# Layer 3 attention on eight cores: the lower halves of the maxima on GpSimd in place of VectorE

## The chip, the cores and the metric

The kernel runs on the 8 cores of one Trainium2 chip. Each core computes two of the 16 batch elements; the cores run the same program. The metric is the device time of the slowest core in microseconds. Engines: TensorE (PE; PEld is its weight load), VectorE (DVE), ScalarE (ACT), GpSimd (POOL) and SyncE (SP), which issues the DMAs here.

## The reference

A small model of four layers, each a gated cross attention and a gated feed-forward part, on x of 16 x 56 tokens x 128 features, with a context of 16 x 1500 tokens. The change lies in the cross attention of the last layer:

```python
def _L3_xattn_ref(Q, K1, K2, Wq, bq, Wk1, bk1, Wk2, bk2, Wv1, bv1, Wv2, bv2, Wo, bo, g0, beta0, g1, beta1):
    ...
    Qp = Q @ Wq + bq
    K1p = K1 @ Wk1 + bk1
    K2p = K2 @ Wk2 + bk2
    V1p = K1p @ Wv1 + bv1
    V2p = K2p @ Wv2 + bv2
    Q_ = _split_heads(Qp)
    K_ = jnp.concatenate([_split_heads(K1p), _split_heads(K2p)], axis=1)
    V_ = jnp.concatenate([_split_heads(V1p), _split_heads(V2p)], axis=1)
    scores = jnp.einsum('bqd,bkd->bqk', Q_, K_) / np.sqrt(DIM).astype(np.float32)
    A = jax.nn.softmax(scores, axis=1)
    out = Q_ + jnp.einsum('bqk,bkd->bqd', A, V_)
    ...
```

The softmax goes over the queries (axis=1): for each key and head, the maximum and the sum are taken over the 56 queries. There are 16 heads of 8 features, and K1 and K2 are both the context, so each batch element has 3000 keys.

## The kernel before

The loop of `layer3_attention` goes over m = 0 to 47: 2 batch elements x 2 key sets x 12 chunks of 125 keys. The keys of a chunk lie on the partitions, and 16 heads x 56 queries = 896 columns in two banks of PSUM. For each m:

- TensorE computes the scores (L2616) from keys and queries, each laid out as bf16 parts in six products.
- VectorE takes the maximum over the queries (`largest`, L2699) into `top`, 16 float32 numbers a key. Read as bf16, each number is two halves: the upper one is its rounding towards zero. `low` (L2706) overwrites the lower half with the difference between the number and its upper half, so that `top_halves` holds the maximum as two bf16 parts, 32 columns.
- TensorE turns these 32 columns (`turn`, L2624), ScalarE copies the result into `minus_T` (`move_turned`, L2669), and TensorE subtracts the maxima from the scores in PSUM by a matmul with `own_head` (`subtract`, L2632).
- ScalarE takes the exponential (`exp`, L2677). GpSimd adds the two halves of each head's 56 queries (`fold`, L2752), VectorE sums the rest (`total`, L2711) and takes the reciprocal (`invert`, L2717), and GpSimd multiplies the value rows by it (`scale`, L2762). TensorE weighs with them (`weigh`, L2646).

Each engine works its own list in order, written out by hand as a loop with a lag for each step: in iteration m TensorE does subtract(m - 2), scores(m), turn(m - 1), a projection, weigh(m - 8); ScalarE exp(m - 2), move_turned(m - 1) and key copies; VectorE a value copy, largest(m), invert(m - 5), low(m), total(m - 4); GpSimd fold(m - 3), scale(m - 6) and up to two key rests. Semaphores alone join the engines.

The same loop prepares the keys and values of the sets 1 to 3. A key piece goes through a projection (L2400), a copy (L2417) and roundings (L2428) on ScalarE, and two subtractions on GpSimd (`rest_keys`, L2435); `KEYS_AT` puts the projections at m = 0, 1, 2; 6, 8, 10; 12, 14, 16, and the two rests one and three iterations later. SyncE then lays the parts out by DMA (L2444). Value pieces are projected at m = 3, 4, 5; 17, 19, 21; 29, 31, 33 (`VALUES_AT`, L2410) and copied by VectorE one iteration later (L2453). At m = 32 VectorE also extracts the result of the first batch element (L2722 to L2727).

Of the kernel before, what the change touches and what calls it, by code (L numbers as in the profile page):

```python
# [21 lines left out]
ALU = mybir.AluOpType  # L22
# [2449 lines left out]
def layer3_attention(k, scope, C):  # L2472
# [9 lines left out]
    PER, TOTAL = SETS3 * CHUNKS, B * SETS3 * CHUNKS  # L2482
    RING, FOLD_RING, SLOTS_S, PAIRS = 9, 4, 2, (0, 4, 2)
# [15 lines left out]
    top = k.sb("top3", [CH, FOLD_RING, HEADS], scope=scope)  # L2499
    top_halves = top[:].bitcast(BF16)  # L2500
# [12 lines left out]
    with nc.Block() as block:  # L2513
        @block.tensor
        def _(pe):
            pe.wait_ge(C.pack_in, 16)
            pe.matmul(ps[:, 5, 0:TOK], w["Wq_rows"], k.xnT[:, 0:TOK], start=True, stop=True).then_inc(q_done, 1)
            pe.matmul(ps[:, 4, 0:TOK], w["Wq"], k.xnT[:, 0:TOK], start=True, stop=True).then_inc(q_done, 1)
            C.values(pe, 0, 1)
            pe.wait_ge(q_split, 1)  # L2520
            for t in range(HT):
                both, first, second = (k.pick[:, kind, t].rearrange("p i r -> p (i r)") for kind in range(3))
                for c in range(len(PRODUCTS) // 2):
                    p0, p1 = PRODUCTS[2 * c][0], PRODUCTS[2 * c + 1][0]
                    out = ps[4 * HD * c:4 * HD * (c + 1), Q_BANK + t // (HT // 2), t % (HT // 2) * TOK:(t % (HT // 2) + 1) * TOK]
                    if p0 == p1:
                        ins = pe.matmul(out, both, q[:, p0, :], start=True, stop=True)
                    else:
                        pe.matmul(out, first, q[:, p0, :], start=True, stop=False)
                        ins = pe.matmul(out, second, q[:, p1, :], start=False, stop=True)  # L2530
            ins.then_inc(q_picked, 1)
            C.values(pe, 0, 2)
# [50 lines left out]
    def pieces_at(steps, m, lag=0):  # L2583

        return [(n, steps[n].index(m - lag)) for n in range(1, B * SETS3) if m - lag in steps[n]]

    with nc.Block() as block:
# [106 lines left out]
        @block.vector  # L2694
        def _(v):
            def largest(m):

                v.wait_ge(s_done, m + 1)
                v.tensor_reduce(top[:, m % FOLD_RING, :].rearrange("p (a h) -> p a h", a=2),  # L2699
                                pair_of(m)[0:CH].rearrange("p a (h q) -> p a h q", q=S), X, ALU.max).then_inc(max_done, 1)  # L2700

            def low(m):

                v.wait_ge(max_done, m + 1)
                low_half, high_half = (top_halves[:, m % FOLD_RING, :].rearrange("p (h i) -> p i h", i=2)[:, i] for i in range(2))
                v.tensor_tensor(low_half, top[:, m % FOLD_RING, :], high_half, ALU.subtract).then_inc(low_ready, 1)  # L2706

            def total(m):

                v.wait_ge(fold_done, m + 1)  # L2710
                v.tensor_reduce(sums[:, m % RING, :], folded[:, m % FOLD_RING, :].rearrange("p (h q) -> p h q", h=HEADS),  # L2711
                                X, ALU.add).then_inc(sum_done, 1)

            def invert(m):

                v.wait_ge(sum_done, m + 1)
                v.reciprocal(rinv[:, m % RING, :], sums[:, m % RING, :]).then_inc(rinv_ready, 1)  # L2717

            def extract(b):

                v.wait_ge(pv_done, PER * (b + 1))
                v.tensor_tensor(ext[:], heads(ps[:, O_BANK, 0:GQ]),  # L2722
                                k.c["group_mask"].unsqueeze(2).to_broadcast([128, 4, S]), ALU.mult).then_inc(o_done, 1)
                v.wait_ge(o_done, 2 * b + 1)
                v.tensor_reduce(red[:], ext[:].rearrange("p h q -> p q h"), X, ALU.add).then_inc(o_done, 1)
                v.wait_ge(o_done, 2 * b + 2)
                v.tensor_tensor(k.attT[:, b * S:(b + 1) * S], red[:], qT[:, b * S:(b + 1) * S], ALU.add).then_inc(att_moved, 1)  # L2727

            for m in range(TOTAL + INV_LAG):
                if m % PER == PV_LAG and m > PER:  # L2730
                    extract(m // PER - 1)
                for n, piece in pieces_at(VALUES_AT, m, 1):
                    C.move_values(v, n, piece)
                if m < TOTAL:
                    largest(m)
                if m >= INV_LAG:
                    invert(m - INV_LAG)
                if m < TOTAL:
                    low(m)
                if SUM_LAG <= m < TOTAL + SUM_LAG:  # L2740
                    total(m - SUM_LAG)
            extract(B - 1)

        @block.gpsimd
        def _(pool):
            def fold(m):

                pool.wait_ge(exped, m + 1)
                if m >= FOLD_RING:
                    pool.wait_ge(sum_done, m - FOLD_RING + 1)  # L2750
                z = heads(pr[:, m % RING, :])
                pool.tensor_tensor(folded[:, m % FOLD_RING, :].rearrange("p (h q) -> p h q", h=HEADS),  # L2752
                                   z[:, :, 0:S // 2], z[:, :, S // 2:S], ALU.add).then_inc(fold_done, 1)

            def scale(m):

                n, c = m // CHUNKS, chunk(m)
                if c == 0:
                    pool.wait_ge(C.v_moved, C.PIECES * (n + 1))
                pool.wait_ge(rinv_ready, m + 1)  # L2760
                by_head = lambda z: z.rearrange("p (h e) -> p h e", e=HD)
                pool.tensor_tensor(by_head(vs[:, m % RING, :]), by_head(C.val[:, n % SETS3, c, :]),  # L2762
                                   rinv[:, m % RING, :].unsqueeze(2).to_broadcast([CH, HEADS, HD]),
                                   ALU.mult).then_inc(C.vs_ready, 1)

            for m in range(TOTAL + SCALE_LAG):
                if FOLD_LAG <= m < TOTAL + FOLD_LAG:
                    fold(m - FOLD_LAG)
                if m >= SCALE_LAG:
                    scale(m - SCALE_LAG)  # L2770
                for i in range(2):
                    for n, piece in pieces_at(KEYS_AT, m, 2 * i + 1):
                        C.rest_keys(pool, n, i, piece)
# [149 lines left out]
```

## Time and profile before

| | |
|---|---|
| time of the unprofiled runs | 583.69 us median of 3 (582.44 to 584.36) |
| the profiled execution | 589.11 us; span of its slowest core 587.3 us |
| spans of the cores 0 to 7 | 577.7, 569.7, 587.3, 580.3, 569.6, 577.1, 570.3, 576.8 us |
| mean granted TensorE clock, core 2 | 0.787 of full speed |
| busy on core 2 | PE 413.4 (70%), DVE 395.8 (67%), ACT 278.5 (47%), POOL 203.5 us (35%) |
| the loop in question on core 2 | first scores at 448.4 us, last weighing until about 562.7 us |

The span goes from the first to the last instruction of a core; the run's time has 1.8 us around it. All rows are of core 2, the slowest, unless another is named. A row of the timeline has the start in us, the duration in us, engine, line, operation, output<-input with shapes, and how often; in brackets stands the idle time of the engine before it and what ended it.

### The profile page before, as it was taken

How to read it: one execution, taken by the hardware profiler on the slowest of the kernel's cores; microseconds unless marked ns; L12 is line 12 of the kernel's file. 1: busy time of each engine (PE TensorE's matmuls, PEld its weight loads, DVE VectorE, ACT ScalarE, POOL GpSimd, SP SyncE). 2: the span in 40 equal slices, each digit the busy share in tenths (PEclk: the TensorE clock that was granted, in tenths of full speed). 3: DMA queues.
4: the chain of work that ended last, by engine and by line, in shares of the span. 5: the costliest groups of instructions: out<-in, count | busy, mean ns of one | idle time of the engine just before them, and what ended most of it. 6: DMA issues, size and time to landing. Idle time of an engine off the chain costs nothing. (4 is left out here: it accounts for less than half of the span.)

```text
span 587.3 us, 10388 instructions; the slowest of 8 cores (569.6 to 587.3 us)
## 1 busy us (share of the span) xinstructions
PE 413.4 (70%) x3911; PEld 272.0 (46%) x3911; DVE 395.8 (67%) x914; ACT 278.5 (47%) x486; POOL 203.5 (35%) x211
## 2 busy tenths in 40 slices
PE   7999999954357888759012699972437679898833
PEld 3456766632125757539011387751325534454411
DVE  2674578765759868835276768643326888999955
ACT  4444245433227868633011389653423667555621
POOL 4316126310003313200213911000225889877820
PEclk9887788875558878978655599995757999999976
DMA  8505910791000390029993100007495999291000
GB/s 236 140 2 74 120 46 1 95 175 42 0 2 0 85 119 8 2 61 264 213 184 92 43 1 24 2 1 200 82 116 85 147 113 109 32 115 14 2 0 5
DMA packets 13742, 44.84 MB, mean 76 GB/s; under 512 B 2474, under 2 KB 2586, under 8 KB 13468
## 3 DMA queue, kind: packets, MB, share of 16 engines
q1 hardware_dynamic: 13692, 44.18, 43.3%
q8 instruction: 31, 0.51, 0.4%
q14 instruction: 19, 0.16, 0.1%
HBM read 25.10 MB, written 0.06 MB: 43 GB/s over the span
## 5 line engine op out<-in xcount | busy, mean ns | idle before, releaser
L2677 ACT ACTIVATE probs<-ps 125x896 f32<-125x896 f32 x48 | 43.9, 914 | 32.3 <-PE ps L2632 32.0
L2699 DVE TENSOR_REDUCE top<-ps 125x16 f32<-125x896 f32 x48 | 52.0, 1083 | 9.5 <-PE ps L2616 9.3
L2752 POOL TENSOR_TENSOR folded<-probs 125x448 f32<-125x448 f32 x48 | 54.5, 1135 | 7.4 <-ACT probs L2677 6.2
L1757 DVE CUSTOM_DVE_ANT_0 l1a_logits<-ps,l1a_mask 112x1000 f32<-112x1000 f32 (+1 forms) x32 | 28.7, 935 | 9.0 <-PE ps L1566 8.7
L2632 PE MATMUL ps<-own_head,minus_top_T 128*128 128x448 bf16 x96 | 26.8, 361 | 6.6 <-ACT minus_top_T L2669 6.6
L1668 ACT ACTIVATE l1a_logits<-l1a_logits,xn_T 112x1500 f32<-112x1500 f32 x16 | 24.8, 1550 | 13.6 <-DVE xn_T L1763 13.5
L1757 DVE CUSTOM_DVE_ANT_0 parts_region<-ps,l2a_fside,l2a_row_floor 112x1000 f32<-112x1000 f32 x16 | 20.1, 1258 | 16.4 <-PE ps L1568 16.2
L810 POOL TENSOR_TENSOR scores<-scores,inverse 128x448 f32<-128x448 f32 x16 | 15.7, 984 | 43.6 <-DVE inverse L775 43.6
L1330 POOL TENSOR_SCALAR tok_tmp<-scratch 128x500 f32<-128x500 f32 x6 | 3.6, 604 | 78.4 <-ACT scratch L1223 78.4
L2616 PEld LDWEIGHTS ps<-q_blocks,k_rows 128*128 128x128 bf16 x384 | 24.1, 100 | 14.0 <-DMA k_rows<-k_parts 4.6
L1683 ACT ACTIVATE l1a_probs_T<-ps 125x448 f32<-125x448 f32 x48 | 23.4, 546 | 15.1 <-PE ps L1581 14.9
L349 PE MATMUL ps<-const_pack,scratch 112*128 112x112 f32 x22 | 6.1, 392 | 34.7 <-DVE scratch L317 34.7
L2616 PE MATMUL ps<-q_blocks,k_rows 128*128 128x112 bf16 x384 | 27.5, 216 | 4.0 <-PEq L2513 2.1
L362 ACT ACT_TABLE_LOAD x17 | 21.8, 1283 | 17.4 <-PEq L1537 10.5
L1668 ACT ACTIVATE parts_region<-parts_region,xn_T 112x1500 f32<-112x1500 f32 x16 | 24.9, 1555 | 10.8 <-DVE xn_T L1763 10.6
L1566 PE MATMUL ps<-k_rows,l2a_q_blocks 96*112 96x500 bf16 x48 | 20.6, 428 | 12.9 <-ACT keys_region L1692 7.4
L1581 PEld LDWEIGHTS ps<-const_pack,l1a_logits 112*125 112x125 f32 x192 | 27.7, 223 | 3.8 <-issue 3.4
L2711 DVE TENSOR_REDUCE sums<-folded 125x16 f32<-125x448 f32 x48 | 29.1, 607 | 0.3 <-POOL folded L2752 0.3
L2646 PE MATMUL ps<-probs,v_scaled 125*32 125x224 f32 x384 | 28.5, 371 | 1.2 <-POOL v_scaled L2762 1.2
L1581 PE MATMUL ps<-const_pack,l1a_logits 112*125 112x112 f32 x192 | 28.3, 306 | 0.0
L692 ACT ACTIVATE scores<-scores 128x448 f32<-128x448 f32 x16 | 9.2, 577 | 39.2 <-DVE scores L765 39.2
L1683 ACT ACTIVATE l2a_probs_T<-ps 125x448 f32<-125x448 f32 x48 | 23.0, 551 | 5.6 <-PE ps L1581 5.6
(411 smaller groups left out, 1132.9 us busy)
## 6 DMA issues: line engine op xcount, KB each, us to landing
k_rows<-parts_region SPq DMA_DIRECT2D x48, 187.5 KB, 20.6
k_rows<-k_parts SPq DMA_DIRECT2D x48, 187.5 KB, 9.6
l2a_fside<-in_fside SPq DMA_DIRECT2D x2, 2625.0 KB, 34.2
experts<-in_experts SPq DMA_DIRECT2D x8, 384.0 KB, 6.9
parts_region<-in_ctxT SPq DMA_DIRECT2D x4, 750.0 KB, 12.3
k_rows<-in_pack_l1a SPq DMA_DIRECT2D x2, 752.0 KB, 18.2
ctx<-in_ctxT SPq DMA_DIRECT2D x2, 750.0 KB, 10.4
l1a_mask<-in_mask SPq DMA_DIRECT2D x2, 656.2 KB, 17.3
```

The lines of the kernel that those rows point to most:

```text
L362: act.activation(k.warmed[:, k.warms:k.warms + 1], k.c["eps"] if src is None else src, func)
L1581: ins = pe.transpose(ps[0:CH, T_BANK + g, j * TP:(j + 1) * TP], lg[:, t % 4, c * CH:(c + 1) * CH], k.ident[0:TP, 0:TP])
L1668: act.activation(lg[:, t % 4, :], lg[:, t % 4, :], ACT.Exp, bias=neg[:, u, t:t + 1], accum_out=sums[:, u, t:t + 1]).then_inc(p_ready, 1)
L1683: act.activation(pT[:, t // 2 % 2, g * GT:(g + n) * GT, t % 2 * TP:(t % 2 + 1) * TP].rearrange("p (g j) n -> p g j n", g=n), ps[0:CH, T_BA ...
L1757: v.tensor_tensor_reduce(by_bank(lg[:, t % 4, part_keys(i)], i), score_banks(i), by_bank(add[:, part_keys(i)], i), 1.0, low[:, u:u + 1] if ...
L2616: ins = pe.matmul(pair_of(m)[:, a, at * TP:(at + 1) * TP], C.kx[:, n % SETS3, t, c * CH:c * CH + 128], qx[:, b, t, :], start=(at == 0), st ...
L2632: ins = pe.matmul(heads(pair_of(m)[:, a, :]), minus_T[:, m % SLOTS_S].rearrange("p a n -> p (a n)"), own_head[:, a * HEADS // 2:(a + 1) * ...
L2646: ins = pe.matmul(ps[32 * g:32 * g + 32, O_BANK, 0:GQ], vs[:, m % RING, 32 * g:32 * g + 32], pr[:, m % RING, g * GQ:(g + 1) * GQ], start=( ...
L2677: act.activation(pr[:, m % RING, :].rearrange("p (a n) -> p a n", a=2), pair_of(m)[0:CH], ACT.Exp).then_inc(exped, 1)
L2699: v.tensor_reduce(top[:, m % FOLD_RING, :].rearrange("p (a h) -> p a h", a=2), pair_of(m)[0:CH].rearrange("p a (h q) -> p a h q", q=S), X, ...
L2711: v.tensor_reduce(sums[:, m % RING, :], folded[:, m % FOLD_RING, :].rearrange("p (h q) -> p h q", h=HEADS), X, ALU.add).then_inc(sum_done, 1)
L2752: pool.tensor_tensor(folded[:, m % FOLD_RING, :].rearrange("p (h q) -> p h q", h=HEADS), z[:, :, 0:S // 2], z[:, :, S // 2:S], ALU.add).th ...
```

## The change

`low` moves from VectorE's list to GpSimd's. It is the same subtraction on the same data, and waits for the same semaphore (`max_done`); it stands behind the fold and ahead of the scaling of its iteration. TensorE's `turn` still waits for `low_ready`, which GpSimd now raises.

```diff
@@ VectorE @@
-            def low(m):
-
-                v.wait_ge(max_done, m + 1)
-                low_half, high_half = (top_halves[:, m % FOLD_RING, :].rearrange("p (h i) -> p i h", i=2)[:, i] for i in range(2))
-                v.tensor_tensor(low_half, top[:, m % FOLD_RING, :], high_half, ALU.subtract).then_inc(low_ready, 1)
...
                     largest(m)
                 if m >= INV_LAG:
                     invert(m - INV_LAG)
-                if m < TOTAL:
-                    low(m)
                 if SUM_LAG <= m < TOTAL + SUM_LAG:
                     total(m - SUM_LAG)
@@ GpSimd @@
+            def low(m):
+
+                pool.wait_ge(max_done, m + 1)
+                low_half, high_half = (top_halves[:, m % FOLD_RING, :].rearrange("p (h i) -> p i h", i=2)[:, i] for i in range(2))
+                pool.tensor_tensor(low_half, top[:, m % FOLD_RING, :], high_half, ALU.subtract).then_inc(low_ready, 1)
...
             for m in range(TOTAL + SCALE_LAG):
                 if FOLD_LAG <= m < TOTAL + FOLD_LAG:
                     fold(m - FOLD_LAG)
+                if m < TOTAL:
+                    low(m)
                 if m >= SCALE_LAG:
                     scale(m - SCALE_LAG)
```

The line numbers behind the edit shift: the subtraction is L2751 after it, the fold L2744, the scaling L2760, the reciprocal L2711 and the sum L2705.

GpSimd's list between the key rests of m = 13 and of m = 15, first of the kernel before (fold is L2752, scaling L2762, rests L2435):

```order
L2435 TENSOR_TENSOR k_rest<-k_T,k_parts 128x500
L2435 TENSOR_TENSOR k_parts<-k_rest,k_parts 128x500
L2752 TENSOR_TENSOR folded<-probs 125x448
L2762 TENSOR_TENSOR v_scaled<-v,rinv 125x128
L2752 TENSOR_TENSOR folded<-probs 125x448
L2762 TENSOR_TENSOR v_scaled<-v,rinv 125x128
L2435 TENSOR_TENSOR k_rest<-k_T,k_parts 128x500
```

The same place after the change:

```order
L2435 TENSOR_TENSOR k_rest<-k_T,k_parts 128x500
L2435 TENSOR_TENSOR k_parts<-k_rest,k_parts 128x500
L2744 TENSOR_TENSOR folded<-probs 125x448
L2751 TENSOR_TENSOR top<-top 125x16
L2760 TENSOR_TENSOR v_scaled<-v,rinv 125x128
L2744 TENSOR_TENSOR folded<-probs 125x448
L2751 TENSOR_TENSOR top<-top 125x16
L2760 TENSOR_TENSOR v_scaled<-v,rinv 125x128
L2435 TENSOR_TENSOR k_rest<-k_T,k_parts 128x500
```

Between each fold and the scaling that follows it now stands the subtraction of the same iteration's maxima.

VectorE's list in an iteration with a value copy and in a plain one, before:

```order
L2453 TENSOR_TENSOR v<-ps,l3a_pack 125x512
L2699 TENSOR_REDUCE top<-ps 125x16
L2717 RECIPROCAL rinv<-sums 125x16
L2706 TENSOR_TENSOR top<-top 125x16
L2711 TENSOR_REDUCE sums<-folded 125x16
L2699 TENSOR_REDUCE top<-ps 125x16
```

And after:

```order
L2453 TENSOR_TENSOR v<-ps,l3a_pack 125x512
L2699 TENSOR_REDUCE top<-ps 125x16
L2711 RECIPROCAL rinv<-sums 125x16
L2705 TENSOR_REDUCE sums<-folded 125x16
L2699 TENSOR_REDUCE top<-ps 125x16
```

The subtraction between reciprocal and sum is gone; the rest keeps its order. TensorE's list is the same in both kernels.

## Rows read from the trace of the kernel before

**Rows 1.** Costs by line in the loop: busy us, mean ns, idle before.

```profile
L2706 DVE TENSOR_TENSOR top<-top 125x16 bf16<-125x16 f32 x48 | 19.0, 395 | 0.2
```

**Rows 2.** Stretch: length, PE, PEld, DVE, ACT, POOL busy, clock, DMA.

```profile
531.00:556.00 25.00, 22.23 (x292) 11.36 (x290) 25.00 (x58) 15.24 (x28) 21.04 (x29) 1.00 0.01 2
```

**Rows 3.** Timeline of a late iteration: VectorE and TensorE's turning.

```profile
513.72 1.08 DVE L2699 TENSOR_REDUCE top<-ps 125x16 f32<-125x896 f32 x1
...
514.71 0.24 DVE L2717 RECIPROCAL rinv<-sums 125x16 f32<-125x16 f32 x1
514.87 0.14 DVE L2706 TENSOR_TENSOR top<-top 125x16 bf16<-125x16 f32 x1
514.92 0.61 DVE L2711 TENSOR_REDUCE sums<-folded 125x16 f32<-125x448 f32 x1
...
515.07 0.20 PE L2624 MATMUL ps<-ident,top 125*32 125x64 bf16 x1 [0.20 <-DVE top L2706]
...
515.45 1.08 DVE L2699 TENSOR_REDUCE top<-ps 125x16 f32<-125x896 f32 x1
```

**Rows 4.** Timeline of m = 30: TensorE and ScalarE.

```profile
522.03 0.55 PE L2632 MATMUL ps<-own_head,minus_top_T 128*128 128x448 bf16 x2
...
522.42 0.56 PE L2616 MATMUL ps<-q_blocks,k_rows 128*128 128x112 bf16 x8
522.62 0.92 ACT L2677 ACTIVATE probs<-ps 125x896 f32<-125x896 f32 x1 [1.80 <-PE ps L2632]
...
522.90 0.20 PE L2624 MATMUL ps<-ident,top 125*32 125x64 bf16 x1
...
523.43 0.25 ACT L2669 ACTIVATE minus_top_T<-ps 32x128 bf16<-32x128 f32 x1
...
523.74 0.55 PE L2632 MATMUL ps<-own_head,minus_top_T 128*128 128x448 bf16 x2 [0.22 <-ACT minus_top_T L2669]
```

**Rows 5.** Timeline with key rests, m = 15: GpSimd, and VectorE's subtraction beside it.

```profile
491.53 1.14 POOL L2435 TENSOR_TENSOR k_parts<-k_rest,k_parts 128x500 bf16<-128x500 f32 x1
...
491.59 1.11 DVE L2706 TENSOR_TENSOR top<-top 125x16 bf16<-125x16 f32 x1
...
492.62 1.13 POOL L2752 TENSOR_TENSOR folded<-probs 125x448 f32<-125x448 f32 x1
...
493.71 0.41 POOL L2762 TENSOR_TENSOR v_scaled<-v,rinv 125x128 f32<-125x128 f32 x1
```

**Rows 6.** Timeline: scores of 12, maximum of 13, turning of 18 and 20.

```profile
481.67 0.57 PE L2616 MATMUL ps<-q_blocks,k_rows 128*128 128x112 bf16 x8 [1.92 <-DMA k_rows<-k_parts]
...
485.98 1.09 DVE L2699 TENSOR_REDUCE top<-ps 125x16 f32<-125x896 f32 x1 [1.88 <-PE ps L2616]
...
500.41 0.23 PE L2624 MATMUL ps<-ident,top 125*32 125x64 bf16 x2 [0.67 <-DVE top L2706]
...
502.16 0.55 PE L2632 MATMUL ps<-own_head,minus_top_T 128*128 128x448 bf16 x2
...
505.30 0.23 PE L2624 MATMUL ps<-ident,top 125*32 125x64 bf16 x2 [0.49 <-DVE top L2706]
```

**Rows 7.** Timeline of core 0: the scores of 12.

```profile
472.28 0.56 PE L2616 MATMUL ps<-q_blocks,k_rows 128*128 128x112 bf16 x8
```

**Rows 8.** Timeline at m = 32: extraction, maximum, subtracting matmul.

```profile
526.96 0.38 DVE L2722 TENSOR_TENSOR extract<-ps,const_pack 128x224 f32<-128x224 f32 x1
...
528.70 1.08 DVE L2699 TENSOR_REDUCE top<-ps 125x16 f32<-125x896 f32 x1
...
531.80 0.55 PE L2632 MATMUL ps<-own_head,minus_top_T 128*128 128x448 bf16 x2
```

**Rows 9.** Timeline of the loop's end: last subtracting matmul and last fold.

```profile
557.78 0.55 PE L2632 MATMUL ps<-own_head,minus_top_T 128*128 128x448 bf16 x2
...
559.37 1.13 POOL L2752 TENSOR_TENSOR folded<-probs 125x448 f32<-125x448 f32 x1 [0.24 <-ACT probs L2677]
```

**Rows 10.** VectorE's subtractions (L2706) alone: length, busy us and count, clock, DMA share, GB/s.

```profile
498.00:556.00 58.00, 6.42 (x29) 1.00 0.36 42
```

## The prediction

> **What bounds the kernel now.** I read the list of costs by line for the layer 3 loop first. It shows what the moved instruction costs where it stands: the 48 subtractions of line 2706 take 19.0 us on VectorE, a mean of 395 ns, although an undisturbed one takes 0.14 us [rows 1, 3]. So 19.0 - 48 x 0.14 = 12.3 us of the row is something else. The timeline says what: the subtraction of m = 14 runs from 491.59 for 1.11 us, while GpSimd works from 491.53 to 492.67, and at that end it is released [rows 5]. In words: this VectorE instruction, whose two inputs both lie in SBUF, stands still until GpSimd's running instruction is done.
>
> The Trainium skill says the same (GPSIMD Engine Reference, section "8. Key points"): GpSimd shares its SBUF interfaces with VectorE and collides with VectorE instructions that have two SBUF inputs. By that rule the change would free 12.3 us of VectorE.
>
> Next I read the busy time by stretch. From 531 us on, VectorE is busy 25.00 of 25.00 us [rows 2], so the late part is VectorE's. In the earlier part, with the key preparation, GpSimd's instructions follow each other without a gap: rest, fold, scaling [rows 5]. Then the timeline of one late iteration: VectorE goes from maximum to maximum in 515.45 - 513.72 = 1.73 us, and TensorE waits 0.20 us for the subtraction before it turns the maxima [rows 3]. Close under it lies another limit. The subtracting matmul at 522.03 releases the exponential at 522.62, behind which ScalarE copies the turned maxima at 523.43, which releases the next subtracting matmul at 523.74 [rows 4]. That ring of TensorE and ScalarE takes 1.71 us an iteration, whatever VectorE does.
>
> Last, three places where the loop waits for something else: the first scores of key set 1 (m = 12) wait 1.92 us for a DMA [rows 6]; on core 0 the same scores do not wait [rows 7]; and the end of the loop hangs on the last fold at 559.37 [rows 9].
>
> **What the change does, term by term.**
>
> *Price on GpSimd.* The trace has no such instruction there. A fold (448 columns) takes 1.13 us, a scaling (128 columns) 0.41 us [rows 5]. That is 2.25 ns a column, and 16 columns would be 410 - 112 x 2.25 = 158 ns. Queued instructions start about 0.05 us before the one in front has ended by the record (fold to scale: 493.71 - 492.62 = 1.09 us), so in a full queue it costs 0.11 us. Bounds: not below zero, and not above the 0.41 us of the scaling, which has eight times the columns. I take 0.11, as the straight line through both neighbours. The Trainium skill (GPSIMD Engine Reference, "4.1 Engine selection") puts GpSimd at about twice VectorE's time for a two-input operation. By that the subtraction would take an estimated 0.28 us, and the sum below would rise by about 0.9 us.
>
> *VectorE's queue.* Maximum to reciprocal is 0.99 us and stays. Reciprocal to sum was 514.92 - 514.71 = 0.21 and becomes about 0.17, since an instruction goes from the sequence. Sum to maximum stays at 0.53. So 1.69 to 1.70 us instead of 1.73, which is under the 1.71 of the ring: a late iteration gains 0.02 us, not 0.04.
>
> *GpSimd's queue.* Fold, new subtraction, scaling: 1.09 + 0.11 + 0.36 (0.41 less the 0.05) = 1.56 us [rows 5], under 1.71. But the order matters more than the sum. Before, GpSimd ran ahead and waited for nobody but the exponentials and reciprocals. Now it stops in each iteration until the maximum of the same m is there, with that iteration's scaling and key rests and the next fold queued behind; and TensorE's turning then waits for GpSimd, with a value or key projection, the weighing and the next subtraction behind it.
>
> *m = 0 to 11.* Here the stall of VectorE vanishes and the scores of m = 12 would be ready some 3 us sooner, an estimate by the same walk as below. On the slowest core they start at 481.67 because of the DMA, already 1.92 us late [rows 6]. The DMA's queue is full, and its last two transfers are issued about 1.2 us later than now, behind the rests on GpSimd. Gain 0; if the DMA is earlier, up to 1.3 us.
>
> *m = 13 to 18.* GpSimd has two key rests in every second iteration, 1.09 us each [rows 5]. The maximum of m = 13 starts at 485.98 [rows 6], so the subtraction can start at 485.98 + 1.09 + 0.07 = 487.14; the 0.07 is what lies between an end and the start that waited for it (514.87 + 0.14 to 515.07 is 0.06) [rows 3]. From there the queue is full: 0.11 + 0.36 + 2 x 1.09 + 1.09 = 3.74 us to the one of m = 14, 0.11 + 0.36 + 1.09 = 1.56 to that of 15, and again 3.74, 1.56, 3.74 to that of 18: 501.48. The turning of 18 follows 0.20 later (0.15 of work and the step to TensorE), at 501.68; before it was at 500.41 [rows 6]. Loss 1.27 us.
>
> *m = 18 to 22.* An iteration with a value projection costs TensorE 1.75 from turning to subtraction (502.16 - 500.41) and 0.87 from there to the next turning (522.90 - 522.03) [rows 4, 6]. With a plain one that makes 2.62 + 1.71 = 4.33 us from the turning of 18 to that of 20. Before it took 505.30 - 500.41 = 4.89, since VectorE was late. The new turning is at 506.01, and GpSimd has its subtraction ready at 501.48 + 1.56 + 2.65 (one rest in it) + 0.20 = 505.89. Gain 0.56, leaving 0.71 us of loss.
>
> *m = 20 to 32.* The subtracting matmul of m = 20 follows its turning by 1.75, at 507.76. Eight steps to m = 28 are seven of 1.71 and one of 0.87 + 1.75 = 2.62 (a value projection): 522.35, where 522.03 stands now [rows 4]. So 0.3 us of loss is left. Then 1.71 to m = 29. The scores of m = 30 end 0.95 after 522.35 (522.42 + 0.56 - 522.03), at 523.30, and VectorE starts the maximum of 30 at 523.35, that of 31 at 525.05, and is done with that iteration at 526.75. Now come the extraction and a value copy, 528.70 - 526.96 = 1.74 us [rows 8]: maximum of 32 at 528.49, subtraction on GpSimd at 528.49 + 1.09 + 0.07 = 529.65, turning 0.20 later at 529.85, subtracting matmul 1.75 later at 531.60. Now it is at 531.80 [rows 8]: 0.2 us of gain. VectorE's stall at m = 31 and its extra instructions were in that piece.
>
> *m = 32 to 47.* Fifteen iterations of 1.71: the last subtracting matmul at 531.60 + 25.65 = 557.25 instead of 557.78 [rows 9], 0.5 us ahead.
>
> *The end.* The last subtraction (m = 47) waits for its maximum, with scaling, fold, scaling, fold, scaling and the last fold queued behind it. The maximum ends at about 555.9, the subtraction starts at 555.97, and 0.11 + 3 x 0.36 + 2 x 1.09 = 3.37 us later the last fold starts at 559.34. It is at 559.37 now [rows 9]. The 0.5 us is gone.
>
> *Sum.* 0 + 1.27 - 0.56 - 0.9 - 0.3 + 0.5 = 0.0 us on the profiled core. Its own run took 589.11 us beside a span of 587.3; the median of the unprofiled runs is 583.69, so I take the difference over, not the time. If the DMA before m = 12 is as on core 0, up to 1.3 us come off. I take a quarter of that: **583.4 us**.
>
> **Rivals.**
> *The stalls were the time.* VectorE is the bound from 498 us on, its 29 subtractions there take 6.42 us where 29 x 0.14 = 4.06 would do [rows 10], 2.4 us of stalls, and one instruction less in each of 30 iterations gives up to 1 us more; with an early DMA 1.3. Then 579 to 581.5. For it speaks a VectorE without a gap in 25 us; against it the 1.71 us ring and GpSimd's in-order queue.
> *GpSimd's small instruction is dear (slower).* At the 0.41 us of the scaling (0.36 queued) GpSimd's late iteration is 1.09 + 0.36 + 0.36 = 1.81 us and becomes the bound. Place: TensorE's turning waits for GpSimd in every iteration. Price: 7 instructions to m = 20 at 0.25 = 1.7 us, about 20 plain iterations at 0.08 = 1.6, and 1 at the end: about 588. It decides from 1.71 - 1.45 = 0.26 us an instruction in the queue.
> *Nothing changes on the path.* The turned maxima are taken up by ScalarE, which is late itself in the key iterations; then the loss at m = 18 is smaller and 583 results, inside my forecast.
>
> **How the numbers follow.** Forecast (within 1.7 us, which is the 0.3% that a measurement can tell from no change) 0.58; stalls were the time 0.17; dear instruction or another queue wait 0.25. The range reaches from the near edge of the gaining rival, 581.3, to a little over half way to the dear instruction's 588, 586.3, with about one in ten left out on either side.
>
> **What would show it.** Right, if the new instruction on GpSimd takes about 0.15 us; if late iterations have a period of 1.71 us with VectorE no longer full; if GpSimd waits for the maxima late in the loop and runs without a gap from m = 13 to 19; if the turning at m = 16 and 18 waits for GpSimd; and if the last fold follows its predecessors without a gap. Wrong, if GpSimd's instruction takes over 0.25 us, if the late period stays at 1.73 or falls under 1.70, or if m = 12 no longer waits for the DMA on the slowest core.

## The result, and the profile after

The changed kernel takes 587.30 us (median of 8 runs) and the kernel before 584.03 us in the same rounds: ratio 1.0058, 95% interval [1.003, 1.0086]. The ratio leaves out two of the changed kernel's eight runs, in which the cores of one die ran at a lower granted clock. The changed kernel is slower by about 0.6%, outside the predicted range of 581.3 to 586.3 us. The profiled execution took 586.47 us; its slowest core is core 6, with a span of 584.7 us.

The spans of the eight cores lie between 573.4 and 584.7 us in it and between 569.6 and 587.3 us before, so a loss of 3 us can't be read from one core. What can be read are the steps of the loop on all eight cores: the time from the first matmul of scores(m) to that of scores(m'), mean of eight cores, one profile each. "End" goes from scores(47) to the start of the last extraction on VectorE. The steps from m = 0 to 3 are left out: they lie between 6.1 and 7.8 us on single cores of either kernel.

| us | 3-11 | 11-12 | 12-13 | 13-19 | 19-34 | 34-47 | end | sum |
|---|---|---|---|---|---|---|---|---|
| before | 21.39 | 2.83 | 2.73 | 14.47 | 33.00 | 22.51 | 8.00 | 104.93 |
| after | 19.67 | 5.46 | 4.30 | 15.35 | 32.08 | 22.21 | 8.91 | 107.98 |
| difference | -1.72 | +2.63 | +1.57 | +0.88 | -0.92 | -0.30 | +0.91 | +3.05 |

The 3.05 us are 0.52% of the time, so the table has the size of what was measured. Most of it stands at m = 12. How far such a row can be trusted is seen below: three kernels whose lists are the same up to m = 11 (the kernel before, "VectorE to 11", "VectorE to 18") have 2.83, 3.23 and 3.02 us from 11 to 12, where cores wait for a DMA, and 21.39 to 21.48 us from 3 to 11, where they don't. The timeline of TensorE on core 6 of the changed kernel (start, duration, engine, line, operation; in brackets the idle time before and what ended it):

```profile
472.13 0.56 PE L2616 MATMUL ps<-q_blocks,k_rows 128*128 128x112 bf16 x8
...
477.42 0.93 PE L2616 MATMUL ps<-q_blocks,k_rows 128*128 128x112 bf16 x8 [2.68 <-DMA k_rows<-k_parts]
478.28 0.28 PE L2624 MATMUL ps<-ident,top 125*32 125x64 bf16 x2
478.49 2.04 PE L2400 MATMUL ps<-ctx,l3a_pack 128*128 128x500 f32 x2
480.46 0.98 PE L2646 MATMUL ps<-probs,v_scaled 125*32 125x224 f32 x8
481.37 0.93 PE L2632 MATMUL ps<-own_head,minus_top_T 128*128 128x448 bf16 x2
482.09 0.95 PE L2616 MATMUL ps<-q_blocks,k_rows 128*128 128x112 bf16 x8
```

The scores of 12 follow those of 11 by 5.29 us. The kernel before has 2.44 us there on five of eight cores and a wait for the DMA on three; after the change all eight wait (4.10 to 7.27 us). What answers to [rows 6] is thus a longer wait, 2.68 against 1.92 us. And what comes behind it is slow: most matmuls of this stretch take 1.7 to 1.8 times their usual time. The same piece on core 0 of the kernel before:

```profile
472.28 0.56 PE L2616 MATMUL ps<-q_blocks,k_rows 128*128 128x112 bf16 x8
472.84 0.23 PE L2624 MATMUL ps<-ident,top 125*32 125x64 bf16 x2
473.00 1.11 PE L2400 MATMUL ps<-ctx,l3a_pack 128*128 128x500 f32 x2
474.04 0.59 PE L2646 MATMUL ps<-probs,v_scaled 125*32 125x224 f32 x8
474.56 0.55 PE L2632 MATMUL ps<-own_head,minus_top_T 128*128 128x448 bf16 x2
474.94 0.56 PE L2616 MATMUL ps<-q_blocks,k_rows 128*128 128x112 bf16 x8
```

The step from 12 to 13 is 2.66 us there and 4.67 us above. The busy time by stretch of core 6 after the change gives the reason (length; PE, PEld, DVE, ACT, POOL busy; then granted clock, DMA share, GB/s):

```profile
471.00:472.00 1.00, 1.00 (x11) 0.32 (x11) 0.86 (x3) 0.66 (x1) 1.00 (x2) 1.00 0.99 138
...
473.00:474.00 1.00, 0.57 (x10) 0.14 (x10) 1.00 (x3) 1.00 (x3) 1.00 (x2) 1.00 0.41 60
474.00:475.00 1.00, 0.55 (x2) 0.11 (x2) 0.46 (x1) 0.35 (x2) 1.00 (x4) 1.00 1.02 177
475.00:476.00 1.00, 0.00 (x0) 0.00 (x0) 0.00 (x0) 0.69 (x1) 1.00 (x2) 1.00 1.16 120
476.00:477.00 1.00, 0.00 (x0) 0.00 (x0) 0.00 (x0) 0.00 (x0) 1.00 (x1) 1.00 1.01 102
477.00:478.00 1.00, 0.58 (x7) 0.59 (x8) 0.00 (x0) 0.00 (x0) 1.00 (x2) 0.59 0.96 111
478.00:479.00 1.00, 1.00 (x7) 0.74 (x6) 0.62 (x1) 0.27 (x1) 0.17 (x1) 0.50 1.11 144
...
483.00:484.00 1.00, 1.00 (x12) 0.30 (x12) 0.92 (x1) 0.54 (x2) 0.00 (x0) 0.50 0.47 84
484.00:485.00 1.00, 1.00 (x14) 0.67 (x13) 0.87 (x4) 0.46 (x1) 0.75 (x3) 1.00 0.60 123
```

TensorE stands idle for the wait, its granted clock falls from 1.00 to 0.50 (2.4 to 1.2 GHz) between 477 and 478 us and comes back at 484 us. The DMA share tells more. At 473 us it is down to 0.41, as most of set 1 has landed. SyncE starts set 2's transfers at 472.75 us, and from 474 us the share is back at 0.96 to 1.16, while the last of set 1 is still on its way: it lands at 477.4 us. In the kernel before, set 2 starts (at 470.45 us on core 0) when set 1 is nearly through, and set 1's last transfer lands at 472.0 us, before the share is full again:

```profile
470.00:471.00 1.00, 0.94 (x19) 0.42 (x15) 1.00 (x3) 1.00 (x3) 1.00 (x3) 1.00 0.15 15
471.00:472.00 1.00, 0.11 (x1) 0.11 (x2) 1.00 (x3) 0.83 (x2) 1.00 (x2) 1.00 0.29 90
```

The other part of the change does what it should. VectorE's nine subtractions in the stretch of m = 3 to 11 took 5.90 us before; GpSimd's eight in the like stretch of the changed kernel take 1.59 us and no longer hold VectorE. First the row of line 2706 on core 0 before, then that of line 2751 on core 6 after:

```profile
448.00:470.00 22.00, 5.90 (x9) 1.00 1.00 140
```

```profile
452.00:472.00 20.00, 1.59 (x8) 1.00 0.99 148
```

Groups of the loop on core 6 after, which answer to [rows 1] and to the folds (busy us, mean ns, idle before and what ended it):

```profile
L2744 POOL TENSOR_TENSOR folded<-probs 125x448 f32<-125x448 f32 x48 | 54.4, 1133 | 0.0
L2760 POOL TENSOR_TENSOR v_scaled<-v,rinv 125x128 f32<-125x128 f32 x48 | 19.3, 405 | 0.0
L2751 POOL TENSOR_TENSOR top<-top 125x16 bf16<-125x16 f32 x48 | 10.4, 217 | 16.0 <-DVE top L2699 15.2
```

All waiting of GpSimd is now in front of the new instruction.

### The profile page after: what moved, and what is told of

Same layout as the page of the kernel before. It is cut to its first block and busy times, and to the rows that moved or that the text cites. A ratio compares the mean times of both kernels' runs of the same rounds, so it can differ in the third digit from the quotient of the medians.

```text
span 584.7 us, 10388 instructions; the slowest of 8 cores (573.4 to 584.7 us)
## 1 busy us (share of the span) xinstructions
PE 416.0 (71%) x3911; PEld 274.6 (47%) x3911; DVE 380.2 (65%) x866; ACT 277.9 (48%) x486; POOL 210.1 (36%) x259
## 5 line engine op out<-in xcount | busy, mean ns | idle before, releaser
L2744 POOL TENSOR_TENSOR folded<-probs 125x448 f32<-125x448 f32 x48 | 54.4, 1133 | 0.0
L1581 PEld LDWEIGHTS ps<-const_pack,l1a_logits 112*125 112x125 f32 x192 | 26.4, 214 | 3.3 <-issue 3.1
L2705 DVE TENSOR_REDUCE sums<-folded 125x16 f32<-125x448 f32 x48 | 27.1, 565 | 1.2 <-POOL folded L2744 1.1
L1581 PE MATMUL ps<-const_pack,l1a_logits 112*125 112x112 f32 x192 | 26.8, 296 | 0.0
```

Source lines behind the costliest of these rows:

```text
L1581: ins = pe.transpose(ps[0:CH, T_BANK + g, j * TP:(j + 1) * TP], lg[:, t % 4, c * CH:(c + 1) * CH], k.ident[0:TP, 0:TP])
```

## The experiments

Theory A of this section: m = 3 to 11 gets faster since VectorE is no longer held, SyncE therefore starts the key transfers of set 2 sooner (it waits for the scores of m = 11), these share the DMA engines with the last ones of set 1, which land later, and TensorE pays twice: with the wait at m = 12, and with the clock behind it. Rivals: the last transfers of set 1 are issued later, since GpSimd's rests stand behind its new instruction; the transfer that loads the second batch element's context is in the way; or GpSimd's instruction itself costs the time, in its queue.

All rows are means of eight cores of one execution, as above. Ratios are to the kernel before, in rounds shared with it.

| us | 3-11 | 11-12 | 12-13 | 13-19 | 19-34 | 34-47 | end | sum | ratio |
|---|---|---|---|---|---|---|---|---|---|
| VectorE to 11 | 21.39 | 3.23 | 3.08 | 15.15 | 32.08 | 22.22 | 8.56 | 105.71 | 0.9989 [0.9953, 1.0026] |
| GpSimd to 11 | 19.68 | 5.55 | 4.07 | 14.08 | 32.91 | 22.51 | 8.00 | 106.80 | 1.0022 [0.9989, 1.0056] |
| after, no context load | 19.66 | 4.88 | 4.12 | 15.44 | 32.07 | 22.22 | 8.91 | 107.30 | 1.0016 [0.9952, 1.008] |
| before, no context load | 21.49 | 2.44 | 2.66 | 14.52 | 32.99 | 22.51 | 8.01 | 104.62 | 1.0011 [0.9979, 1.0043] |
| after, set 2 later | 19.58 | 3.43 | 3.20 | 15.39 | 32.08 | 22.21 | 8.57 | 104.46 | 1.0034 [1.0001, 1.0068] |
| after, rests first | 20.02 | 5.16 | 4.09 | 15.37 | 32.08 | 22.21 | 8.57 | 107.50 | 1.0036 [1.0008, 1.0063] |
| before, spare instruction | 20.77 | 3.78 | 3.47 | 15.08 | 33.72 | 22.51 | 8.01 | 107.34 | (one run, 588.87 us) |
| after, TensorE kept busy | 19.57 | 5.51 | 3.15 | 15.27 | 33.08 | 22.21 | 8.56 | 107.35 | 1.0059 [1.0025, 1.0093] |
| VectorE to 18 | 21.48 | 3.02 | 2.74 | 14.44 | 31.91 | 22.24 | 8.73 | 104.56 | 0.9964 [0.9936, 0.9992] |
| before, set 2 later | 21.59 | 2.53 | 2.64 | 14.53 | 33.00 | 22.50 | 8.01 | 104.80 | 0.9978 [0.9954, 1.0003] |
| VectorE to 18, set 2 later | 21.39 | 2.78 | 2.64 | 14.51 | 31.91 | 22.21 | 8.92 | 104.36 | 0.9962 [0.9932, 0.9992] |
| VectorE at both ends, set 2 later | 21.49 | 2.62 | 2.64 | 14.51 | 31.90 | 22.81 | 8.00 | 103.97 | 0.9985 [0.9964, 1.0006] |

### The two halves of the loop: who makes the lower halves, and where

VectorE makes the lower halves up to m = 11 and GpSimd from m = 12 on. Beside the changed kernel, where VectorE has its `low` from before again:

```diff
@@ VectorE @@
...
+                if m < 12:
+                    low(m)
@@ GpSimd @@
-                if m < TOTAL:
+                if 12 <= m < TOTAL:
                     low(m)
```

> VectorE makes the lower halves for m = 0 to 11, GpSimd from m = 12 on. Theory A (the loss arises before and at m = 12: with VectorE freed TensorE arrives there sooner, the last key transfers of set 1 land later, TensorE idles, its granted clock falls and the step from m = 12 to 13 takes 4.3 us where 2.7 was usual): that step is back at 2.7 us on most cores, m = 3 to 12 at 24.2 us, and the time is within 1 us of the kernel before (ratio 1.000). Theory B (the loss is GpSimd's full queue from m = 13 to 19 and at the loop's end): the ratio stays near 1.006.

And the other way round, GpSimd up to m = 11 and VectorE from m = 12 on (with a semaphore of its own):

> The other half: GpSimd makes the lower halves for m = 0 to 11 alone, VectorE from m = 12 on (with a semaphore of its own). Theory A: the step from m = 12 to 13 takes about 4.3 us and m = 3 to 12 about 25 us; ratio about 1.005. Theory B: no slower than the kernel before, ratio 1.000 or below.

The loss before m = 13 follows the first part. With VectorE to 11 the steps 3 to 13 take 27.70 us (before 26.95), with GpSimd to 11 29.30 us (after 29.43). The 0.75 us between the first two are spread between executions, as both kernels have the same lists up to m = 11. The longer step 13 to 19, the late gain and the longer end go with GpSimd from 12 on: 15.15, 32.08 and 8.56 us there, 14.08, 32.91 and 8.00 in the other. The ratios alone would not have told the two apart, as their intervals overlap.

### The context load left out

The load of the second element's context runs beside the key transfers. In both kernels it is left out here, so the second element is computed with the first one's context:

```diff
-            pe.wait_ge(C.ctx_in, 16 * (n // SETS3 + 1))
+            pe.wait_ge(C.ctx_in, 16)
...
-            C.load_ctx(sp, 1)
```

> The changed kernel without the 750 KB load of the second batch element's context, which stands ahead of the key transfers of set 1 (the keys of sets 2 and 3 are then made from the first element's context, so that part of the result is left out). Theory A: the key transfers land about 5 us earlier, no core waits for them at m = 12, the step from 12 to 13 takes about 2.7 us, and this is faster than the same cut of the kernel before by about 1.5 us. Theory B: it is slower than that cut by about 3 us, as with the load.

> The kernel before with the same cut (no load of the second element's context; the same part of the result is left out). Both theories: like the kernel before on the cores that had no wait at m = 12, so a ratio of 0.997 to 1.000; it is the reference for the changed kernel with this cut.

Without it the changed kernel still takes 4.88 and 4.12 us for the two steps, and by the steps it is 2.68 us behind the kernel before with the same edit. The transfers of set 1 did not land some 5 us earlier, as I had expected, but 0.6 us (24.50 against 25.08 us after scores(3)). The step 11 to 12 is 0.6 us shorter than with the load, and 0.4 in the kernel before, which is no more than the spread between executions; the load is not what the change ran into.

### The key transfers of set 2 held back

In the changed kernel SyncE waits two iterations longer before it starts those of set 2:

```diff
-                    sp.wait_ge(s_done, CHUNKS * (n - 1))
+                    sp.wait_ge(s_done, CHUNKS * (n - 1) + (2 if n == 2 else 0))
```

> The changed kernel, with SyncE starting the key transfers of set 2 two iterations later (after the scores of m = 13 in place of m = 11). Theory A1 (set 1's last transfers land late because set 2's start 1.7 us sooner and share the DMA engines with them): the last landing of set 1, 25.1 us after the scores of m = 3 in the changed kernel and 23.7 before, returns to about 23.7, and the scores of m = 12 follow it. Theory A2 (they land late because their last two are issued 1.4 us later, behind GpSimd's queue): it stays at 25.1. In both the step from m = 12 to 13 stays near 4 us, since TensorE still arrives early and idles.

The loss at m = 12 nearly goes: 3.43 and 3.20 us instead of 5.46 and 4.30. Both theories had expected some 4 us for the second of these steps; on five of the eight cores, whose granted clock stayed at 1.00, it is 2.60 us. Where the loss went is seen in the transfers, taken from the DMA records of the trace, in us after the first matmul of scores(3), mean of eight cores:

| | last issue of set 1 ends | last landing of set 1 | scores of 12 | first issue of set 2 |
|---|---|---|---|---|
| before | 8.68 | 23.71 | 24.21 | 22.00 |
| after | 10.15 | 25.08 | 25.13 | 20.28 |
| after, set 2 later | 10.19 | 22.94 | 23.01 | 26.89 |
| after, rests first | 9.19 | 25.14 | 25.19 | 20.64 |
| before, set 2 later | 8.82 | 23.64 | 24.12 | 27.35 |

With set 2 out of the way, set 1's last transfer lands 2.1 us sooner, although nothing about set 1 was changed. That is beyond the spread between executions: the four kernels in which GpSimd makes the early lower halves, with the context load and with set 2 not held back, have 24.79 to 25.18 us, the four in which VectorE makes them 23.71 to 24.44, and the four with set 2 held back 22.94 to 23.70. Core 4 of this kernel, busy time by stretch, then the scores of 12:

```profile
463.00:469.00 6.00, 5.05 (x56) 2.39 (x53) 3.96 (x8) 4.76 (x9) 5.67 (x9) 1.00 1.06 125
469.00:472.00 3.00, 1.53 (x20) 0.50 (x17) 1.73 (x3) 2.35 (x5) 3.00 (x7) 1.00 0.44 45
```

```profile
472.24 0.57 PE L2616 MATMUL ps<-q_blocks,k_rows 128*128 128x112 bf16 x8 [0.83 <-DMA k_rows<-k_parts]
```

The DMA share falls to 0.44 before the scores of 12, where the changed kernel had 0.96 to 1.16; the wait is 0.83 us and the clock stays at 1.00.

The trace also shows the two sets overlap. A transfer gives 16 completion marks. On five of the eight cores of the changed kernel some marks of set 2 come before the last of set 1, in the kernel before on one, and in this kernel on none. The Trainium skill (DMA: Bandwidth & Descriptors, "Queues, rings and completion order") says that completion isn't first in, first out per issuing engine; the marks agree.

The whole time does not settle it: by the steps this kernel should be level with the one before, and its runs have 588.09 us (585.24 for the kernel before in the same rounds) and a ratio of 1.0034 [1.0001, 1.0068], between that and the changed kernel's 1.0058. The steps are of one execution each, and I can't name what stands between the two. That the overlap causes the wait rests on the steps and the landings; that it costs the whole time its 0.6% is not shown by this run.

### The key rests ahead of the lower half

GpSimd's rests of set 1 go ahead of the new instruction up to m = 5, so that the last transfers are issued 1.0 us sooner:

```diff
                     fold(m - FOLD_LAG)
+                if m <= 5:
+                    rests(m)
                 if m < TOTAL:
                     low(m)
                 if m >= SCALE_LAG:
                     scale(m - SCALE_LAG)
...
+                if m > 5:
+                    rests(m)
```

> The changed kernel, with GpSimd's key rests of set 1 (m = 1 to 5) ahead of the subtraction of the same iteration instead of behind the scaling. The last two transfers of set 1 are then issued by about 8.7 us after the scores of m = 3, as before, not 10.1. Theory A2: last landing back at about 23.7 us after the scores of m = 3. Theory A1: unchanged at 25.1. The turnings of m = 1 to 5 come up to 1.1 us later.

The issue moved (9.19 instead of 10.15 us) and the last landing did not (25.14 against 25.08). The rival of the late issue falls.

### The price alone

The kernel before, with an additional subtraction of the same shape on GpSimd into a buffer that nobody reads, and nobody waits for it:

```diff
                     fold(m - FOLD_LAG)
+                if m < TOTAL:
...
+                    pool.tensor_tensor(low_half, k.ident[0:CH, 0:HEADS], high_half, ALU.subtract)
```

> The kernel before, with a spare subtraction of the same shape and types (125x16, bfloat16 out of a float32 and a bfloat16 input) on GpSimd between fold and scaling in each iteration, which waits for nobody and for which nobody waits. It shows the price alone: by the line through fold and scaling 0.16 us, 0.11 in a full queue; by the changed kernel's trace 0.21 us and 0.17. Then the key-rest stretch m = 13 to 19 is up to 1 us longer than 14.5 us. The waiting theory says the late iterations stay at 1.73 us and the end of the loop at 8.0 us.

Price without a wait: 13 to 19 take 0.6 us more and 19 to 34 0.7 us more; from 34 on nothing. The longer queue of GpSimd alone does this while the key rests are in it. That 3 to 11 falls by 0.6 us here, with the stalls of VectorE elsewhere, was not expected; again the first issue of set 2 is sooner (21.39 us after scores(3)) and the step to 12 longer (3.78), as theory A has it for a faster start.

### The clock behind the wait

Four times eight matmuls whose results are overwritten stand ahead of the scores of 12 in the changed kernel, and run while TensorE would wait:

```diff
+                if m == CHUNKS:
+                    pe.wait_ge(exped, m - len(PAIRS) + 1)
+                    for i in range(4 * HT):
+                        a, at = divmod(i % HT, HT // 2)
+                        pe.matmul(pair_of(m)[0:TP, a, at * TP:(at + 1) * TP], qx[:, b, i % HT, :], ...)
```

> The changed kernel, with 32 spare matmuls (112 columns each, into the PSUM banks that the scores of m = 12 overwrite) that TensorE works off while it waits for the key transfers of set 1. Clock theory: the granted clock stays at its upper level and the step from m = 12 to 13 takes about 2.7 us in place of 4.3, so the loop is 1.5 us shorter and the ratio to the kernel before about 1.003. Against it (the step is long because GpSimd holds the turning and scaling back): it stays above 4 us.

Core 6 of it, timeline of TensorE and the busy time behind:

```profile
468.81 1.81 PE L2608 MATMUL ps<-q_blocks 128*112 128x112 bf16 x32
471.60 0.57 PE L2622 MATMUL ps<-q_blocks,k_rows 128*128 128x112 bf16 x8 [0.97 <-DMA k_rows<-k_parts]
472.09 0.23 PE L2630 MATMUL ps<-ident,top 125*32 125x64 bf16 x2
472.25 1.11 PE L2400 MATMUL ps<-ctx,l3a_pack 128*128 128x500 f32 x2
```

```profile
471.00:474.00 3.00, 2.40 (x21) 1.09 (x22) 1.73 (x3) 0.87 (x2) 2.06 (x5) 1.00 1.00 120
```

The step 11 to 12 is as long as before the edit (5.51 us). On five cores the clock stays at 1.00 and 12 to 13 takes 2.60 us; on the other three TensorE still idled 1.8 to 2.4 us before the scores of 12, their mean granted clock in the step is 0.50 to 0.70, and it takes 3.5 to 4.7 us. The mean is 3.15 us, not 4.30. So of the 1.57 us lost in this step at least 1.15 are the clock. The length of the wait alone doesn't tell whether the clock falls: core 1 of the changed kernel idled 1.50 us and lost it, core 6 of "GpSimd to 11" idled 1.70 us and kept it. The Trainium skill (TensorE: Matmul & The Clock Gate, Part 1, on the HAM clock gate) calls 1.2 GHz the idle state, which activity releases; the rows agree, as the clock of core 6 of the changed kernel fell behind rows with TensorE busy 0.00 and came back while it was busy 1.00. The step from 33 to 34 became 1.0 us longer in this kernel, and ate the gain. On core 6 the eight matmuls of a weighing break off there after three, at 520.53 us, and go on at 521.61, and the profile shows nothing that TensorE waited for; the same stands in this step on all eight cores. Why stays open.

### Putting the parts together

VectorE keeps the lower halves up to m = 18; GpSimd has key rests in its queue up to m = 19, those of set 3 last:

```diff
@@ VectorE @@
...
+                if m < 19:
+                    low(m)
@@ GpSimd @@
-                if m < TOTAL:
+                if 19 <= m < TOTAL:
                     low(m)
```

> VectorE makes the lower halves up to m = 18 and GpSimd from m = 19 on. Theory A (the loss of the change lies in m = 3 to 13, by the key transfers, and in m = 13 to 19, by GpSimd's backlog; later steps gain): the table of loop steps is before's up to m = 19 (3 to 11 21.4 us, 11 to 12 about 2.8, 12 to 13 2.7, 13 to 19 14.5) and the changed kernel's from there (9.80, 10.25, 12.03, 22.21, end 8.57), 111.3 us in all where before has 111.9 and the changed kernel 115.3; ratio to before 0.999. Rival B (the late gain exists only since the early steps were late): m = 19 to 34 take before's 33.0 us again, not 32.1, and the ratio is 1.001 or more.

The kernel before with the transfers of set 2 held back, by the line shown above (`+ (2 if n == 2 else 0)`) and nothing else:

> The kernel before, with the key transfers of set 2 started two iterations later, as in the version that took the loss away from the changed kernel. Theory A (set 2's transfers and the last of set 1's share the DMA engines; before had a short overlap too, which showed as a wait at m = 12 on three of the eight cores): 11 to 12 takes 2.44 us on all cores and 12 to 13 2.66, 0.46 us less in the mean, the loop 111.4 us, ratio 0.999. Rival B (a later start of set 2 is itself worth 3 us, whatever the change): the last landing of set 1 comes as much earlier and the loop falls to about 109 us, ratio 0.995. Rival C: set 2 is late at m = 24, and the steps 23 to 29 grow.

Both edits at once:

> Both edits: VectorE up to m = 18, GpSimd from m = 19 on, and set 2's key transfers two iterations later. Theory A: the gains add up, 111.3 less 0.46 = 110.8 us for the loop, 1.1 us under before, ratio 0.998. Rival B: within 0.2 us of before.

And with VectorE again for the last four, which have a semaphore of their own:

```diff
@@ VectorE @@
-                if m < 19:
+                if m < 19 or 44 <= m < TOTAL:
                     low(m)
@@ GpSimd @@
-                if 19 <= m < TOTAL:
+                if 19 <= m < 44:
                     low(m)
```

> As the one before, and VectorE makes the lower halves again from m = 44 on, where the last iterations drain. Theory A (the end's +0.57 us comes of GpSimd doing the last few lower halves between its folds, 8.57 us against 8.00): the end takes 8.0 us again, the loop 110.3 us, ratio 0.997. Rival B (the end is 0.57 us longer since GpSimd is that much behind by m = 44 already): the end stays at 8.5 us.

VectorE to 18 is faster than the kernel before, 0.9964 [0.9936, 0.9992], and the steps 19 to 34 take 31.91 us, less than in any kernel above it: the late gain stands by itself, rival B falls. The steps save only 0.4 us in all (0.6 were expected), and the ratio stands for about 2 us; the steps of one execution don't account for the rest. Four cores still wait at m = 12, as three do in the kernel before, and on one the end is 9.93 us.

The kernel before with set 2 later takes 0.3 us less at 11 to 12 and 0.2 more at 3 to 11, not 3 us less, and the last landing stays where it was (23.64 against 23.71). In the kernel before, set 2 starts only 1.7 us ahead of that landing, with most of set 1 through (share 0.15 above); in the changed kernel it starts 4.8 us ahead. So the kernel before pays nothing for its overlap that these rows can tell from the spread. Steps 23 to 29 stay at 10.37 us, so set 2 is not late. Both edits at once save 0.6 us (1.1 expected).

The last one is the surprise. The end is 8.00 us again, but 34 to 47 takes 0.60 us more. All of it is in the step from 46 to 47, 2.30 us on every core instead of 1.71. The timeline of core 7 after the switch at m = 44 shows what had vanished:

```profile
546.41 0.41 POOL L2769 TENSOR_TENSOR v_scaled<-v,rinv 125x128 f32<-125x128 f32 x1
...
546.48 0.37 DVE L2707 TENSOR_TENSOR top<-top 125x16 bf16<-125x16 f32 x1
...
548.23 1.14 POOL L2753 TENSOR_TENSOR folded<-probs 125x448 f32<-125x448 f32 x1
...
548.46 0.95 DVE L2707 TENSOR_TENSOR top<-top 125x16 bf16<-125x16 f32 x1
...
549.46 0.20 PE L2625 MATMUL ps<-ident,top 125*32 125x64 bf16 x1 [0.76 <-DVE top L2707]
...
551.01 0.13 DVE L2707 TENSOR_TENSOR top<-top 125x16 bf16<-125x16 f32 x1
```

VectorE's subtraction of 546.48 ends at 546.85, when GpSimd's scaling of 546.41 does (546.82), and that of 548.46 at 549.41, when the fold of 548.23 does (549.37). TensorE waits 0.76 us for the second. In the kernel before, a late subtraction takes 0.14 us [rows 3]; switched over in mid-stream, the first meets a scaling and the second a fold, and the durations are the same on all eight cores. Neither of my two theories foresaw it.

## Why the prediction was wrong, point by point

**The step that failed is "m = 0 to 11", gain 0.** It said that the scores of 12 would be ready earlier (by some 3 us) but are fixed by the DMA's landing, as on the profiled core [rows 6]. They are fixed by the landing, but the landing is not fixed. The scores of 11 come 1.7 us earlier, and SyncE's transfers of set 2 hang on them; started at 20.3 instead of 22.0 us after scores(3), they move the last landing of set 1 from 23.7 to 25.1. From 3 to 12 that is +0.9 us, where 0 stood. I had looked at what a faster VectorE does to TensorE, not at what it starts.

**A term was missing: the clock.** A wait of about 2 us was in [rows 6] already, and I took it as a wait only. The trace of the kernel before had the price: on core 2, which waited, the step from 12 to 13 takes 3.32 us at a mean granted clock of 0.76, on the cores without a wait 2.66 us at 1.00. With all eight cores waiting, it costs 1.6 us more. These two make +2.5 us of the +3.05. The other part of the step came as forecast: the last two transfers of set 1 are issued later, by 1.5 us where 1.2 stood, and by the run with the rests first that costs nothing.

**Price on GpSimd.** Measured 0.217 us an instruction, and 0.17 to 0.18 in a full queue, where 0.158 and 0.11 were predicted:

```profile
472.68 0.23 POOL L2751 TENSOR_TENSOR top<-top 125x16 bf16<-125x16 f32 x1
...
472.85 0.41 POOL L2760 TENSOR_TENSOR v_scaled<-v,rinv 125x128 f32<-125x128 f32 x1
```

The straight line through fold and scaling was too cheap for so small an instruction; the price is inside my bounds, and under the 0.26 us from which the dear instruction would have decided. The estimate from the Trainium skill in the prediction, 0.28 us, was too high by about as much as mine was too low. So the instruction was not dear enough to slow the late iterations.

**m = 13 to 18, then 18 to 22.** GpSimd's queue is full there, as predicted:

```profile
484.79 1.13 POOL L2435 TENSOR_TENSOR k_rest<-k_T,k_parts 128x500 f32<-128x500 f32 x1
485.88 1.14 POOL L2435 TENSOR_TENSOR k_parts<-k_rest,k_parts 128x500 bf16<-128x500 f32 x1
486.97 1.13 POOL L2744 TENSOR_TENSOR folded<-probs 125x448 f32<-125x448 f32 x1
488.06 0.21 POOL L2751 TENSOR_TENSOR top<-top 125x16 bf16<-125x16 f32 x1
488.24 0.41 POOL L2760 TENSOR_TENSOR v_scaled<-v,rinv 125x128 f32<-125x128 f32 x1
488.60 1.14 POOL L2744 TENSOR_TENSOR folded<-probs 125x448 f32<-125x448 f32 x1
489.70 0.22 POOL L2751 TENSOR_TENSOR top<-top 125x16 bf16<-125x16 f32 x1
```

+0.88 us to m = 19 and -0.17 from 19 to 23: +0.71 in all, where +1.27 - 0.56 = +0.71 was predicted. The two parts split elsewhere, since the table steps from scores to scores and the prediction from turning to turning. In its own terms, mean of eight cores: from the maximum of 13 to the turning of 18 14.90 us before and 16.15 after, +1.25; from there to the turning of 20 4.89 and 4.35, -0.54. That the first fits so well is in part luck. The forecast was 15.70 us for that stretch, 0.45 too short, mostly by the price that was too low; and the profiled core, from which it was subtracted, had 14.43, 0.5 less than the mean. From one lower half to the next I had 3.74 and 1.56 us and the timeline has 3.81 (484.25 to 488.06) and 1.64 (488.06 to 489.70). TensorE's turning now waits for GpSimd, as the waits of the loop on core 6 show (us in total, times, longest):

```profile
POOL top L2751 <- DVE top L2699: 15.2, 10, 3.0
...
PE ps L2624 <- POOL top L2751: 5.0, 9, 1.1
```

**m = 20 to 32.** Predicted -0.9; from 23 to 34 it is -0.76.

**m = 32 to 47.** The period is 22.21 / 13 = 1.708 us, before 22.51 / 13 = 1.732, as predicted (1.71 and 1.73). VectorE is no longer full, though less clearly than I expected: GpSimd is nearly full as well. Core 6 after, the stretch that answers to [rows 2]:

```profile
531.00:556.00 25.00, 21.57 (x286) 11.02 (x290) 24.83 (x46) 15.36 (x29) 24.05 (x44) 1.00 0.01 3
```

**The end.** Predicted +0.5, the gain lost to the last folds; measured +0.56 on six cores. The folds follow each other without a wait, the last at 557.15 on core 6. On cores 0 and 2 it is +1.94: TensorE idles 0.84 and 0.87 us for the last scalings, as it does on core 6 too, but on core 0 the clock falls. The same 32 weighings on core 6 and then on core 0:

```profile
558.70 1.72 PE L2646 MATMUL ps<-probs,v_scaled 125*32 125x224 f32 x32 [0.87 <-POOL v_scaled L2760]
```

```profile
554.49 3.13 PE L2646 MATMUL ps<-probs,v_scaled 125*32 125x224 f32 x32 [0.87 <-POOL v_scaled L2760]
```

The granted clock in 555 to 557 us of core 0 is 0.50, that of core 6 in 559 to 561 is 1.00.

**The rivals.** "The stalls were the time" put 1.3 us on the early part, and 1.7 us came from 3 to 11; but they were given back at m = 12 with interest. Late in the loop it put up to 3.4 us. Of that 1.2 us came from 19 to 47 in the changed kernel, and 1.1 us from 19 to 34 with the lower halves left on VectorE up to m = 18. "Dear instruction or another queue wait" had the sign and nearly the time (588), but not by its mechanism: the late period did not rise.

## What to carry to other kernels

When an edit makes a stretch faster that stands ahead of a wait for a transfer, look up what else the end of that stretch starts: here it was the next set's transfers, which pushed back the very landing that was waited for. A wait of TensorE costs more than its length when the granted clock falls in it, so price the step behind it from rows at 1.2 GHz. And an instruction can be worth moving in one part of a loop and not in another: here it pays from m = 19 on, where GpSimd has but the last key rest left in its queue.

## What the hardware showed that I had not expected

- Transfers issued later delay earlier ones on the same DMA engines: the last landing of set 1 comes 25.08 us after scores(3) with set 2 started at 20.28, and 22.94 with set 2 started at 26.89. In the kernel before, with set 2 held back, it is 23.64; the 0.7 us between these two is not explained, though three kernels that are alike up to m = 11 differ by as much (23.71 to 24.44).
- GpSimd's subtraction of 125 x 16 takes 0.22 us, against 0.14 on VectorE when undisturbed, and 0.17 us in a queue.
- How long VectorE's instruction with two SBUF inputs is held depends on where it falls in GpSimd's list: 0.37, 0.95 and 0.13 us for the same instruction in three iterations in a row.
